# Attention with a routed feed-forward layer: values of two steps together, and the router's ranking moved

### What does this kernel compute?

```python
xn = layernorm(x)
scores = einsum('bqhd,bkhd->bhqk', q, k) * 16 ** -0.5
out = einsum('bhqk,bkhd->bqhd', softmax(scores), v).reshape(B, T, 256) @ Wo

s_choice = (sigmoid(xf @ router_weight.T) + router_bias).reshape(T, 4, 4)
group_scores = top_k(s_choice, 2)[0].sum(-1)
keep = the two best groups; the others get -1e9
topk_idx = top_k(masked, 4)[1]
w = 2.5 * scores[topk_idx] / sum(scores[topk_idx])
ffn = sum over e of w[e] * (silu(xf @ w_gate[e].T) * (xf @ w_up[e].T)) @ w_down[e].T

return x + out + ffn
```

### What does the change do?

Value products come after the third score product of every second step, for the two steps before. Probabilities have three buffers, so that the exponentials of a step wait for the values of three steps earlier. The maximum pairs stand at four fixed places in two steps, and the turning of the maxima comes in step 14. The ranking of the groups stays beside the maxima of the first group, in other places; GpSimd adds the bias and turns the comparison into a mask, and VectorE ranks the experts beside the maxima of the second group. The third buffer takes room that two of the five buffers of gathered rows had a part in; these two are loaded after the values of group 8.

```diff
-    AHEAD = 5
-    SLOTS = (1, 2, 5, 8)
-    PASS = (1, 104)
-    TURN_AT = 111
-    NEXT_PASS = (111, 20)
+    AHEAD = 4
+    PLACES = ((0, 3), (1, 0), (1, 3))
+    PROBS = 3
...
+        def pair_at(s, r):
+            if s % 2 == 0 and r == 2:
+                return 2 * s
+            for i, (odd, at) in enumerate(PLACES):
+                if (s % 2, r) == (odd, at):
+                    return 2 * (s - odd) + 1 + i
+            return None
...
             sp.wait_ge(scattered, 16 * (E + NT * TOPK))
-            for d in range(XGR):
+            for d in range(XGR - 2):
                 load_rows(d)
             negmax(FFN_AT + 1)
+            sp.wait_ge(pv_done, STEPS * FFN_AT + STEPS + PV0)
+            for d in range(XGR - 2, XGR):
+                load_rows(d)
...
+            pool.tensor_tensor(choice, scores[:, :, :].rearrange("p t (g e) -> p t g e", g=EG), b4, ALU.add
+                               ).then_inc(choice_done, 1)
...
+            pool.wait_ge(ranked, 2)
+            r_(pool.tensor_tensor(same, same, earlier[:, :, :].unsqueeze(1).broadcast_to([P, NT, EG, EG]), ALU.mult))
+            r_(pool.tensor_tensor(more, more, same, ALU.add))
+            r_(pool.tensor_tensor(halved, more[:, :, :, 0:2], more[:, :, :, 2:4], ALU.add))
+            r_(pool.tensor_tensor(rank, halved[:, :, :, 0], halved[:, :, :, 1], ALU.add))
...
                         if r == 0:
-                            act.wait_ge(pv_done, STEPS * n + s - 1 + PV0)
+                            act.wait_ge(pv_done, STEPS * n + s + 1 - PROBS + PV0)
...
+            def rank_experts(v):
+                fourth = top8[:, :, 3:4].broadcast_to([P, NT, E])
+                if 5 <= v < 21:
+                    if v == 5:
+                        dve.wait_ge(masked_done, 1)
+                    for t in range(2 * (v - 5), 2 * (v - 4)):
+                        last = dve.max(top8[:, t, :], masked[:, t, :])
+                    pick(last)
...
                     if m == 1:
+                        rank_groups(v)
+                    if m == 2:
                         rank_experts(v)
-                    if m == 2:
-                        compare_experts(v)
...
+                        if s == STEPS - 2 and r == 3 and n + 1 < NGRP:
+                            turn_maxima(n + 1)
                         beside(n, s, r)
-                        if r == 2:
+                        if r == 2 and s % 2 == 0:
                             if s > 0:
+                                values(n, s - 2)
                                 values(n, s - 1)
                             elif n > 0 and n != FFN_AT + 1:
+                                values(n - 1, STEPS - 2)
                                 values(n - 1, STEPS - 1)
```

More of the change, by code:

```diff
@@ L111, in build_layer @@
         tile_col = sb("tile_col", [P, 2], I32)
-        ring = sb("ring", [P, XGR, 2, RW], F32)
+        ring = [sb(f"ring{s}", [P, 2, RW], F32) for s in range(XGR - 2)]
         sa = ExitStack()
@@ L147, in build_layer @@
         rt.close()
+        c_lo, c_hi = choice[:, :, :, 0:PG:2], choice[:, :, :, 1:PG:2]
+        pair_max = work[0][:, :, 0:2 * EG].rearrange("p t (g e) -> p t g e", g=EG)
+        pair_min = work[1][:, :, 0:2 * EG].rearrange("p t (g e) -> p t g e", g=EG)
+        first, second, third = small[:, 0, :, :], small[:, 1, :, :], small[:, 2, :, :]
+        more = work[0][:, :, :].rearrange("p t (g e) -> p t g e", g=EG)
+        same = work[1][:, :, :].rearrange("p t (g e) -> p t g e", g=EG)
+        halved = work[2][:, :, 0:2 * EG].rearrange("p t (g e) -> p t g e", g=EG)
+        other = gsc[:, :, :].unsqueeze(2).broadcast_to([P, NT, EG, EG])
+        own = gsc[:, :, :].unsqueeze(3).broadcast_to([P, NT, EG, EG])
+        rank, keep, drop = small[:, 0, :, :], small[:, 1, :, :], small[:, 2, :, :]
+        masked = both[:, 1, :, :]
         sw = ExitStack()
@@ L177, in build_layer @@
         bb = ExitStack()
-        probs = [sb(f"probs{p}", [P, REP, BANK], F32, bb) for p in range(2)]
+        probs = [sb(f"probs{p}", [P, REP, BANK], F32, bb) for p in range(PROBS)]
         QS[FFN_AT % RING] = sb(f"QS{FFN_AT % RING}", [P, REP, SEQ], BF16, bb)
@@ L194, in build_layer @@
         h_lo = [sb(f"h_lo{p}", [P, 2 * P], F32R) for p in range(2)]
+        ring += [sb(f"ring{s}", [P, 2, RW], F32) for s in range(XGR - 2, XGR)]
+        sb("up_to_QS", [P, 16 * P - 4 * RW], F32)
         y_sb = [sb(f"y_sb{p}", [P, 2, D], F32) for p in range(YR)]
@@ L219, in build_layer @@
         pick_step, picks_done, tiles_done = sem("pick_step"), sem("picks_done"), sem("tiles_done")
+        choice_done, ranked, masked_done = sem("choice_done"), sem("ranked"), sem("masked_done")
         tiles_stored = sem("tiles_stored")
@@ L359, in load_rows @@
                     sp.wait_ge(h_done, d - XGR + 1)
-                sp.dma_start(ring[:, d % XGR, :, :], xg_d[d]).then_inc(xg_loaded[d % XGR], 16)
+                sp.dma_start(ring[d % XGR][:, :, :], xg_d[d]).then_inc(xg_loaded[d % XGR], 16)
             def store_rows(d):
@@ L450, in _ @@
                                pattern=[[1, EG], [-1, EG]], channel_multiplier=0).then_inc(consts, 1)
-            pool.memset(ring[:, 0, 0, :], 0.0).then_inc(zero_set, 1)
+            pool.memset(ring[0][:, 0, :], 0.0).then_inc(zero_set, 1)
             pool.memset(XB[:, :, D:RW], 0.0).then_inc(zero_set, 1)
@@ L483, in _ @@
             pool.wait_ge(scores_done, 1)
+            pool.wait_ge(bias_loaded, 16)
             for q in range(2):
                 pool.wait_ge(parts_stored[q], 16 * 3 * NBLK // 2)
+            b4 = bias_sb[:, :].rearrange("p (a g e) -> p a g e", a=1, g=EG).broadcast_to([P, NT, EG, PG])
+            pool.tensor_tensor(choice, scores[:, :, :].rearrange("p t (g e) -> p t g e", g=EG), b4, ALU.add
+                               ).then_inc(choice_done, 1)
             r_(pool.memset(before_p[:, :], 1.0))
@@ L492, in _ @@
             w_split(0)
+            pool.wait_ge(ranked, 2)
[3 more added lines that the diff above has]
+            r_(pool.tensor_tensor(rank, halved[:, :, :, 0], halved[:, :, :, 1], ALU.add))
+            r_(pool.tensor_scalar(keep, rank, 2.0, None, ALU.is_lt))
+            r_(pool.tensor_scalar(drop, keep, -NEG_INF, NEG_INF, ALU.mult, ALU.add))
+            r_(pool.tensor_tensor(choice, choice, keep.unsqueeze(3).broadcast_to([P, NT, EG, PG]), ALU.mult))
+            pool.tensor_tensor(choice, choice, drop.unsqueeze(3).broadcast_to([P, NT, EG, PG]), ALU.add
+                               ).then_inc(masked_done, 1)
             def prefix_e(src, hold):
@@ L611, in _ @@
                 pool.indirect_dma_start(xg[:, :], bass.IndirectOffsetOnAxis(pads[:, e:e + 1], 0),
-                                        ring[:, 0, 0, :], None).then_inc(scattered, 16)
+                                        ring[0][:, 0, :], None).then_inc(scattered, 16)
             pool.wait_ge(tiles_stored, 16)
@@ L736, in exps @@
                         if r == 0:
-                            act.wait_ge(pv_done, STEPS * n + s - 1 + PV0)
+                            act.wait_ge(pv_done, STEPS * n + s + 1 - PROBS + PV0)
                         act.wait_ge(st_done, UNITS * n + u + 1)
-                        act.activation(probs[s % 2][:, r, :], banks[bank_of(u, p, n == NGRP - 1)][:, :], ACT.Exp,
+                        act.activation(probs[(STEPS * n + s) % PROBS][:, r, :], banks[bank_of(u, p, n == NGRP - 1)][:, :], ACT.Exp,
                                        scale=SCALE).then_inc(exp_done, 1)
@@ L869, in _ @@
                     ln_stats(c + 4)
-            soon = AHEAD + sum(at <= SLOTS[2] for at in places(PASS, PAIRS - AHEAD)) - 1
-            middle = AHEAD + sum(at <= 2 * REP * KT + SLOTS[2] for at in places(PASS, PAIRS - AHEAD)) - 1
+            soon, middle = AHEAD, AHEAD + 2 * KT
             def pick(ins):
@@ L879, in _, with rank_groups @@
             step[0] = 0
[L880 to L900, removed]
+            def rank_groups(v):
+                if v == 8:
+                    dve.wait_ge(choice_done, 1)
                     dve.tensor_tensor(pair_max, c_lo, c_hi, ALU.max)
                     pick(dve.tensor_tensor(pair_min, c_lo, c_hi, ALU.min))
-                elif v == 7:
+                elif v == 10:
                     dve.tensor_tensor(first, pair_max[:, :, :, 0], pair_max[:, :, :, 1], ALU.max)
@@ L906, in rank_experts @@
                     pick(dve.tensor_tensor(third, pair_min[:, :, :, 0], pair_min[:, :, :, 1], ALU.max))
-                elif v == 8:
+                elif v == 13:
                     pick(dve.tensor_tensor(second, second, third, ALU.max))
+                elif v == 16:
                     pick(dve.tensor_tensor(gsc[:, :, :], first, second, ALU.add))
[L910 to L927, removed]
@@ new lines, in rank_groups @@
+                elif v == 19:
+                    dve.tensor_tensor(more, other, own, ALU.is_gt).then_inc(ranked, 1)
+                elif v == 22:
```

(28 more changed lines are left out.)

### What does the profiler show before the change?

The page is one execution under the profiler, slowest core; times in us unless marked ns, Lnnn a source line. Parts: engine busy times, 40 slices in busy tenths (PEclk is TensorE's granted clock), DMA queues, the critical chain, the costliest instruction groups (busy, mean ns, idle before and its releaser), DMA issues.

```text
span 1112.0 us, 18582 instructions
## 1 busy us (share of the span) xinstructions
PE 1053.8 (95%) x6436; PEld 488.2 (44%) x6436; DVE 846.4 (76%) x1170; ACT 741.9 (67%) x1442; POOL 524.3 (47%) x514
## 2 busy tenths in 40 slices
PE   5998899999999999999999999999999999999996
PEld 4871122222222222222299999995222222222236
DVE  7879998888888888888755555556887888888315
ACT  5860466667777777777766566566777777777870
POOL 1440404903877776768300000003868888877800
PEclk9995799999999999999999999999999999999998
DMA  5637104051432534525056667667594964856306
GB/s 166 178 108 113 58 1 106 2 105 23 84 75 105 151 121 126 155 87 170 9 166 203 205 206 228 195 208 150 76 167 81 168 92 63 123 102 117 50 13 227
DMA packets 137113, 132.92 MB, mean 120 GB/s; under 512 B 32000, under 2 KB 120576, under 8 KB 137024
## 3 DMA queue, kind: packets, MB, share of 16 engines
q1 hardware_dynamic: 110384, 95.36, 33.0%
q0 software_dynamic: 25408, 35.97, 16.7%
q10 hardware_dynamic: 1232, 0.42, 0.1%
HBM read 73.59 MB, written 56.66 MB: 117 GB/s over the span
## 4 chain that ended last, share of the span: by engine, by line
PE 72%; DVE 14%; DMA 5%; ACT 4%; issue 3%; SPq 1%; DVEq 0%; ACTq 0%
PE psum L1160 18%; PE psum L1080 17%; PE psum L1194 17%; PE psum L263 16%; DVE qmax L850 8%; DMA ring<-xg 3%; ACT probs L739 3%; PE psum L1236 2%; PE psum L1256 1%; DMA attn_inv<-inv 1%; DVE stats L806 1%; DVE rest L860 1%; DVE xT_lo L837 1%; DMA XB<-x_in 0%; DMA attn_sum<-O_sb 0%
## 5 line engine op out<-in xcount | busy, mean ns | idle before, releaser
L739 ACT ACTIVATE probs<-psum 128x512 f32<-128x512 f32 x1024 | 551.2, 599 | 191.8 <-PE psum L1194 168.9
L850 DVE TENSOR_REDUCE qmax<-psum 128x1 f32<-128x1024 f32 x512 | 603.7, 1218 | 95.2 <-PE psum L1080 94.2
L1080 PE MATMUL psum<-KS,QS 96*128 96x512 bf16 x1024 | 319.4, 395 | 15.1 <-DVE qmax L850 13.3
L640 POOL DMA_INDIRECT XB<-yg,slots x128 | 198.0, 1547 | 275.2 <-DMA yg<-y_sb 227.5
L1194 PE MATMUL psum<-QS,KS 99*128 99x512 bf16 x1024 | 318.1, 385 | 2.0 <-ACT probs L739 1.2
L1160 PE MATMUL psum<-probs,V 128*32 128x512 f32 x2048 | 274.2, 607 | 4.1 <-ACT probs L739 1.9
L1194 PEld LDWEIGHTS psum<-QS,KS 99*128 99x128 bf16 x1024 | 94.5, 97 | 335.7 <-ACT probs L739 261.7
L1080 PEld LDWEIGHTS psum<-KS,QS 96*128 96x128 bf16 x1024 | 95.4, 99 | 117.8 <-DVE qmax L850 50.7
L626 POOL DMA_INDIRECT xg<-XB,slots x128 | 123.0, 961 | 42.1 <-issue 40.8
L998 DVE TENSOR_TENSOR fx_lo<-psum,fx_hi 128x512 fp32r<-128x512 f32 x72 | 49.7, 691 | 52.9 <-ACT fx_hi L748 52.8
L1160 PEld LDWEIGHTS psum<-probs,V 128*32 128x32 f32 x2048 | 40.6, 108 | 110.8 <-ACT probs L739 104.9
(11 more groups left out here) (204 smaller groups left out, 1075.1 us busy)
## 6 DMA issues: line engine op xcount, KB each, us to landing
ring<-xg SPq DMA_DIRECT2D x72, 260.0 KB, 3.0
yg<-y_sb SPq DMA_DIRECT2D x72, 256.0 KB, 2.1
QS<-q_parts SPq DMA_DIRECT2D x96, 128.0 KB
XB<-x_in SPq DMA_DIRECT2D x16, 512.0 KB, 5.7
attn_num<-O_sb SPq DMA_DIRECT2D x64, 64.0 KB
num_sb<-attn_num SPq DMA_DIRECT2D x8, 512.0 KB, 5.9
out<-XB SPq DMA_DIRECT2D x8, 512.0 KB, 8.1
q_parts<-part SPq DMA_DIRECT2D x8, 384.0 KB, 2.6
```

The costliest lines, as they stand in the source:

```text
L640: pool.indirect_dma_start(XB[:, t, 0:D], None, yg[:, :], bass.IndirectOffsetOnAxis(slots[:, k, t:t + 1], 0), compute_op=ALU.add).then_inc( ...
L739: act.activation(probs[s % 2][:, r, :], banks[bank_of(u, p, n == NGRP - 1)][:, :], ACT.Exp, scale=SCALE).then_inc(exp_done, 1)
L850: dve.tensor_reduce(qmax[:, v:v + 1], psum[:, at:at + 2 * BANK], AX_X, ALU.max).then_inc(mx_read, 1)
L1080: last = pe.matmul(banks[bank + half], QS[p][0:KROWS, head, P * qt:P * (qt + 1)], KS[p][0:KROWS, BANK * half:BANK * (half + 1)], start=Tru ...
```

### What were the times without the change?

| | |
|---|---|
| median of three runs | 1110.78 us |
| profiled execution, its span | 1114.03 us, 1112.0 us |
| TensorE matmul busy | 1053.8 us (95%) |
| VectorE, ScalarE, GpSimd busy | 846.4, 741.9, 524.3 us |
| chain that ended last | TensorE 72%, VectorE 14%, DMA 5%, ScalarE 4% |
| value, maximum, score products in that chain | 18%, 17%, 17% |
| a group in the steady part, from last maximum to last maximum | 311.40 to 357.72 us |
| feed-forward stage | about 555 to 760 us |

### What did the forecast say?

A loop through three score banks, exponentials and the two-step batch was to take 5.85 to 6.05 us against 5.67: 22 to 45 us more, 8 back from the ranking, net 14 to 37, so 1134 us, 1100 to 1156.

### What happened to the run time?

Slower: a run takes 3.0% more time than it did.

The kernel after takes 1143.93 us against 1111.3 us in the same comparison: a ratio of 1.0305 (95% interval 1.0273 to 1.0338). One of the four runs of the kernel before took 2057.62 us, and the ratio leaves it out. The kernel is slower, as forecast, and 10 us above the predicted 1134.

The account below looks back on a forecast made before the run.

Parts of the forecast that it names:

- too few score banks for a batch of that length: Steady steps: with three score banks, the third score product waits for an exponential, closing a loop of 5.85 to 6.05 us.
- The loop's sum: Two steady steps: exponentials, score product, maximum pair, entry and batch sum to 5.85 to 6.05 us, against 5.67.
- The net: Whole kernel: loop's cost of 22 to 45 us less what the ranking gives back, 14 to 37 us more.
- the groups that run the loop: Eight pairs of steps in 14 groups, 0.2 to 0.4 us each, cost 22 to 45 us; the last group stays.
- the ranking's return: First group: VectorE's extra ranking work costs an estimated 10 us, of which 8 return when spread and shared.
- The way to the faster side: Steady steps: exponentials run ahead, two steps take 5.45 us, kernel ends at 1078 us; faster by over 2% given 0.16.

### Why was the prediction right, and where it was off?

- **The main cause, forecast rightly: too few score banks for a batch of that length.** Score products have three PSUM banks, so one waits for the exponential three units earlier (a unit is one head of one step). A batch of two steps' values holds TensorE for 1.85 us, and ScalarE has only three exponentials for that time; five of the next eight must then be done before the score product ahead of the next batch is let through. Two steps take 5.97 us instead of 5.67, and ScalarE idles 1.62 us in them. With the values put behind every step again, and nothing else undone, two steps took 5.67 and the kernel 1105.73 us instead of 1143.93: the pairing alone cost 38.2 us. With three banks instead of seven in the last group, where no maxima run, two steps went from 4.04 to 5.22 us. With exponentials of half the width, which leave out half of ScalarE's part of the softmax, the loop let go: 5.67. The Trainium skill, in "Trainium Kernel Development and Optimization", Best Practices, says that "consistent bubbles can mean SBUF/PSUM ran out"; the runs with three and seven banks agree, with 1.19 us of ScalarE idle per two steps in the one and none in the other.

- **The loop's sum.** The forecast added up one round of the loop from rows of the kernel before (score product to first exponential, five exponentials, the score product that waits for the fifth, a maximum pair, the batch) and got 5.85 to 6.05 us for two steps; 5.97 was measured. The batch was put at 1.75 to 1.95 and measured 1.85, so pairing does save 0.15 of 2 x 1.00. For the last group with three banks 5.2 to 5.3 was forecast and 5.22 measured. Over the groups the cost was put at 22 to 45 us, for 14 groups. A group took 2.57 us longer (48.84 against 46.27), and 15 groups run the loop, all but the last: 38.6 us, against 38.2 by the run with values behind every step.

- **The ranking returned less than forecast.** Forecast were 10 us of cost in the first interval between copies of the maxima rows, of which 8 return. The cost was there: 56.47 us against 46.27 for a steady group. With the ranking moved and values behind every step the interval took 51.98, at nearly the steady pace of before (46.41), so 4.5 us came back; in the kernel after it took 52.69, of which the slower pace makes 2.6, so some 6 came back there. The rest stayed. The granted clock there was 0.50 from 112 to 121 us with the ranking in its old and in its new place, so a part of the 10 us was probably not the ranking's; how large a part is not shown. Over the whole kernel all of the change but the pairing was worth 3.7 us (1105.73 against 1109.41 us; 0.4%, interval 0.2 to 0.6%). No run put the ranking back alone.

- **What was off by 10 us.** The net was put at 14 to 37 us and measured 32.6; the 1134 us took 23 of it, which is 31 for the loop less 8 for the ranking. Measured were 38.2 and 3.7. The mechanism and the time of a round were right; the terms that were mis-sized are the groups that run the loop, 15 and not 14, and the ranking's return, and both erred to the same side.

- **The way to the faster side.** It held that exponentials run ahead and two steps take 5.45. They did not: two steps took 5.97. Even without the loop 5.45 was not reached: with half-width exponentials two steps took 5.67, and the maximum pairs waited 0.20 and 0.37 us for VectorE. So in that run what pairing saves on TensorE brought nothing with maxima at these places.

- **Fixed places of the maxima.** They were no cause: with the old spread and paired values the kernel took 1147.33 us in one run, and two steps 5.88.

### What carries over to other kernels?

Before work is gathered into a longer batch on one engine, follow the loop through the buffers that its neighbour needs: the batch, plus the neighbour's work that must be done before the next batch may start, is a floor for the round, whatever the busy sums say. Here three banks hold three exponentials (about 1.6 us, at 0.52 each) against a batch of 1.85; with seven banks in the last group the same batch left ScalarE without a gap, at 4.04 us for two steps. The saving of a batch (0.15 us) is small beside what a closed loop can cost (0.30 us), so count the units in hand first.

### What had not been expected

In each of the two main profiles a few small VectorE instructions once took far longer than usual. In the kernel after:

```profile
912.63 2.95 POOL L683 TENSOR_TENSOR attn<-num_sb,inv_sb 128x1024 f32<-128x1024 f32 x1
913.00 2.64 DVE L976 SCALAR_TENSOR_TENSOR mparts<-qmax,zero 128x32 bf16<-128x32 f32 x1
...
915.64 1.04 POOL L686 CAST attn_hi<-attn 128x1024 fp32r<-128x1024 f32 x1
915.67 1.05 DVE L979 SCALAR_TENSOR_TENSOR mrest<-qmax,mparts 128x32 f32<-128x32 f32 x1
...
916.76 2.39 POOL L688 TENSOR_TENSOR attn_lo<-attn,attn_hi 128x1024 fp32r<-128x1024 f32 x1
916.99 2.21 DVE L984 TENSOR_TENSOR mparts<-mrest,mparts 128x32 bf16<-128x32 f32 x1
919.25 0.34 PE L1161 MATMUL psum<-ident_bf,mparts 128*96 128x128 bf16 x1 [4.28 <-DVE mparts L984]
```

As a rule each of these VectorE instructions takes 0.19 us. TensorE idled 4.28 us for them, and behind that its granted clock was 0.50, the lower level of 1.2 GHz, from 921 to 925 us, where it had been 1.00 before the wait. Over 900 to 950 us it was 0.93. In the kernel before, two of them took 0.72 and 1.68 us near 215 us, with 0.93 in the stretch of 200 to 250.

What they waited for can be read beside them. Each long one began while GpSimd (POOL) ran an elementwise instruction and ended 0.06, 0.04 and 0.05 us after that one did (915.64 after 915.58, 916.72 after 916.68, 919.20 after 919.15). In the kernel before, the two end 0.04 and 0.05 us after a GpSimd instruction too, and so do all five in the other runs' profiles that took over 0.7 us. That points to GpSimd as what holds them up. It is not every GpSimd instruction: the same four VectorE instructions took 0.19 us each beside indirect DMAs in most groups and, near 211 us in the kernel after, beside a TENSOR_SCALAR. No run moved GpSimd's work. Being at different places in the two profiles, the wait shifts a few us between stretches of the table above.
